# Flamingo block with routed experts: routing arithmetic and base rows moved into the eighth stage of a step

**Profile.** How to read it: one execution, slowest core, us unless ns; L and a number is a source line. 1 busy time by engine, 2 the same in 40 slices (tenths; PEclk the granted TensorE clock), 3 DMA queues, 4 the chain that set the end, 5 groups by cost and what they waited for, 6 DMA issues and landing times. The chain is left out here.

```text
span 1705.6 us, 33019 instructions
## 1 busy us (share of the span) xinstructions
PE 1482.6 (87%) x9936; PEld 936.1 (55%) x9936; DVE 976.2 (57%) x2345; ACT 807.1 (47%) x1845; POOL 932.4 (55%) x1153
## 2 busy tenths in 40 slices
PE   1966989999999989989989987942999999999997
PEld 0212344444444444444443443432999999999997
DVE  1826667677677677677677555522444444444443
ACT  0451755755755755755755753521333333333332
POOL 5276766678678678678678353221334334433443
PEclk9987999989989999999999988966999999999999
DMA  5545564556455555556455434116142443244211
GB/s 171 156 128 157 162 180 134 155 158 199 151 171 186 155 173 183 160 173 186 147 182 163 145 121 111 63 37 255 54 147 60 151 150 122 93 151 151 61 57 32
DMA packets 112509, 238.41 MB, mean 140 GB/s; under 512 B 20624, under 2 KB 74772, under 8 KB 110295
## 3 DMA queue, kind: packets, MB, share of 16 engines
q1 hardware_dynamic: 76198, 147.66, 28.4%
q0 software_dynamic: 22656, 78.48, 13.4%
q10 hardware_dynamic: 13488, 10.17, 2.2%
HBM read 144.14 MB, written 93.14 MB: 139 GB/s over the span
## 5 line engine op out<-in xcount | busy, mean ns | idle before, releaser
L811 DVE TENSOR_REDUCE neg<-max_ps 128x1 f32<-128x512 f32 (+3 forms) x1024 | 564.6, 585 | 297.9 <-PE max_ps L492 150.1
L680 ACT ACTIVATE probs<-key_ps 128x512 f32<-128x512 f32 (+3 forms) x1024 | 499.5, 520 | 348.8 <-PE key_ps L509 197.8
L489 PE MATMUL max_ps<-k_stack,q_stack 96*128 96x512 bf16 (+3 forms) x1024 | 365.4, 362 | 75.0 <-DVE neg L811 33.9
L506 PE MATMUL key_ps<-q_stack,k_stack 99*128 99x512 bf16 (+3 forms) x1024 | 356.1, 351 | 22.7 <-ACT probs L680 17.5
L489 PEld LDWEIGHTS max_ps<-k_stack,q_stack 96*128 96x128 bf16 x1024 | 102.2, 100 | 293.3 <-DVE neg L811 173.4
L506 PEld LDWEIGHTS key_ps<-q_stack,k_stack 99*128 99x128 bf16 x1024 | 101.6, 100 | 153.4 <-ACT probs L680 92.7
L1448 PE MATMUL y_ps<-weights,hidden_t 128*128 x1278 | 171.4, 290 | 4.8 <-issue 3.4
L1448 PEld LDWEIGHTS y_ps<-weights,hidden_t 128*128 128x128 f32 x1278 | 158.3, 194 | 6.7 <-issue 6.7
L1424 PE MATMUL gate_ps<-weights,rows_t 128*128 x852 | 156.2, 332 | 6.5 <-DMA weights<-w_split 5.3
L1348 DVE TENSOR_TENSOR hidden<-silu,up_ps 128x352 f32<-128x352 f32 x142 | 74.0, 521 | 137.4 <-PE up_ps L1424 137.4
L1424 PE MATMUL up_ps<-weights,rows_t 128*128 x852 | 148.4, 323 | 0.0
(11 more groups left out here) (182 smaller groups left out, 2115.8 us busy)
## 6 DMA issues: line engine op xcount, KB each, us to landing
w_split<-w_parts POOLq DMA_DIRECT2D x32, 704.0 KB
weights<-w_split SPq DMA_DIRECT2D x8, 2816.0 KB, 11.0
weights<-w_split SPq DMA_DIRECT2D x8, 1280.0 KB, 13.1
rows<-rows_in ACTq DMA_DIRECT2D x71, 129.0 KB
w_split<-w_parts POOLq DMA_DIRECT2D x16, 512.0 KB
kept_sb<-kept SPq DMA_DIRECT2D x16, 512.0 KB, 5.8
parts_cross_q<-parts_q SPq DMA_DIRECT2D x48, 128.0 KB
parts_cross_k<-parts_k SPq DMA_DIRECT2D x48, 128.0 KB
```

Of the source, the lines that this page charges most:

```text
L489: r = mm(ps[:, 0:keys], q_stack[g][0:KROWS, hd, qt * P:(qt + 1) * P], k_stack[g][0:KROWS, hd, 0:keys], start=True, stop=not own)
L506: r = mm(ps[:, q0:S], k_stack[g][0:KROWS + NEGROWS, hd, kt * P:(kt + 1) * P], q_stack[g][0:KROWS + NEGROWS, hd, q0:S], start=True, stop=no ...
L680: act.activation(probs[:, kt % 2, hd, q0:S], key_ps[j % 2][:, q0:S], ACT.Exp).then_inc(m["exp_done"], 1)
L811: v.tensor_reduce(neg[:, g % 2, hd, qt:qt + 1], max_ps[(n * 16 + j) % MAX_RING][:, 0:keys], op=ALU.max, axis=AX.X, negate=True).then_inc(m ...
```

**Starting point.**

- time, median of 3 runs: 1713.26 us (1711.63 to 1713.75)
- profiled execution: 1707.33 us, span 1705.6 us
- TensorE matmul busy: 1482.6 us (87%)
- VectorE busy: 976.2 us (57%)
- ScalarE busy: 807.1 us (47%)
- GpSimd busy: 932.4 us (55%)

**Reference program.**

```python
# x, ctx: (8, 512, 256), 16 heads of 16; 8 experts, hidden 704, top 2
x = x + tanh(g_xattn) * attention(layernorm(x), ctx, ctx)          # "cross", no mask
n = layernorm(x)                                                   # kept as xn
h = n + self_attention(rmsnorm(n, g1), wq, wk, wv, causal, rope) @ wo   # "own"
logits = rmsnorm(h, g2) @ w_router
topw, topi = top_k(softmax(logits), 2); topw /= topw.sum()
y = h + sum_k topw[k] * expert[topi[k]](rmsnorm(h, g2))            # silu(x wg) * (x wu) @ wd
out = x + tanh(g_ffn) * y
```

**Modification.** Three pieces of work of VectorE move: ranks from unit (6, 3, 2) to (7, 1, 2), positions from (6, 3, 3) to (7, 2, 0), weights from (6, 3, 3) to (7, 2, 2); stages count from zero, so stage 7 is the eighth. They now follow the work on x1 at (7, 0, 0) to (7, 1, 0). On GpSimd the two operations of the base rows move from the start of stage 6 to the `extra` of stage 7, behind the normalisation of x1.

```diff
-                    if at == (6, 3, 2) and past is not None:
+                    if at == (7, 1, 2) and past is not None:
 
                         aux_full(dve, "rank", past, 0)
                         step.wait(dve, m["hot_r"], past + 1)
...
                         v.tensor_tensor(where[:, :, :], where[:, :, :], regions, ALU.add).then_inc(m["rank_r"], 1)
                         step.wait(dve, m["rank_r"], past + 1)
-                    if at == (6, 3, 3) and past is not None:
+                    if at == (7, 2, 0) and past is not None:
                         for k in range(2):
                             r = v.tensor_tensor(picked[:, k, :, :], where[:, :, :], hot[:, k, :, :], ALU.mult)
                         chain.link(r)
                         chain.link(v.tensor_reduce(pos_f[:, :], picked[:, :, :, :].rearrange("p k t e -> p (k t) e"), op=ALU.add, axis=AX.X))
                         step.wait(dve, m["scat"], past * (2 * QT * 16))
                         chain.link(v.tensor_copy(pos_i[:, :], pos_f[:, :]))
-                    if at == (6, 3, 3) and past is not None:
+                    if at == (7, 2, 2) and past is not None:
                         step.wait(dve, m["gap_exp"], past + 1)
                         chain.link(v.tensor_scalar(mix[:, 1, :], e_gap[:, :], 1.0, None, ALU.add))
...
-                    if s == 6 and past is not None:
-
-                        step.wait(pool, m["base_st"], past * 16)
-                        aux_free(pool, "wo", past, DC - 1)
-                        step.wait(pool, m["kept_ld"], (past + 1) * 32)
-                        chain.link(g_.tensor_scalar(base[:, :, :], h[:, :, :], gate[:, 1:2], 0.0, ALU.mult, ALU.add))
-                        g_.tensor_tensor(base[:, :, :], base[:, :, :], kept[:, 0, :, :], ALU.add).then_inc(m["h_base"], 1)
...
                         normalise(1, xn, x1, r_1, "xn_done")
+                    if s == 7 and past is not None:
+
+                        step.wait(pool, m["base_st"], past * 16)
+                        aux_free(pool, "wo", past, DC - 1)
+                        step.wait(pool, m["kept_ld"], (past + 1) * 32)
+                        chain.link(g_.tensor_scalar(base[:, :, :], h[:, :, :], gate[:, 1:2], 0.0, ALU.mult, ALU.add))
+                        g_.tensor_tensor(base[:, :, :], base[:, :, :], kept[:, 0, :, :], ALU.add).then_inc(m["h_base"], 1)
```

**Outcome.** The kernel now needs 0.86% less time.

| | before | after |
|---|---|---|
| time, median | 1713.26 us (1703.86 to 1715.65, 5 runs) | 1699.03 us (1691.37 to 1704.42, 5 runs) |
| ratio | | 0.9914, interval 0.9891 to 0.9937 |
| profiled span | 1705.6 us | 1689.6 us |

The account below looks back on a forecast made before the run. VectorE, not TensorE, was taken to set the pace in the last quarter of the seventh stage and the eighth. A weighted 2.2 us times six steps is 13 us, so 1700 us was predicted, range 1687 to 1713.

Parts of the forecast that it names:

- What bounds the seventh and eighth stage: Last quarter of seventh stage and eighth: VectorE sets the pace; moving 2.4 us of small operations returns TensorE about 2 us per step.
- What the slow clock does: Behind the x1 work: a stretch at 1.2 GHz remains, leaving 1 to 2 us per step; if it disappears, about 4 us.
- the stretch at 1.2 GHz: TensorE's 7 us at granted clock 0.51 behind the x1 maxima, expected to remain a little later.
- the 2.2 us: Weighted gain per step, between 1 to 2 us if the slow stretch remains and about 4 us if it disappears.
- The base rows cost nothing: GpSimd's two base operations, about 3.6 us, fit its 3.76 us wait, cost little and take nothing from stage seven's path.
- The sum: Weighted 2.2 us in each of six steps with a batch to route and one ahead: 13 us gained.
- The way to the other side: Slow stretch wholly on eighth stage's products, base rows delaying splitting and loads over 1 us per step: 1720 us; slower, chance 0.12.

**Why the time was predicted well and its mechanism only in part.**

**What bounds the seventh and eighth stage.** The change moves three pieces of routing arithmetic on VectorE behind the work on x1 (the residual of the cross attention and its statistics), and on GpSimd the two operations of the base rows. The prediction said that VectorE sets the pace there, that 2.4 us of small routing operations stand ahead of the maxima TensorE waits for, and that moved behind the work on x1 they find room. That was right. With these moves of VectorE alone the kernel took 1691.84 us, where the kernel before took 1714.52 us beside it, ratio 0.9873 (0.9842 to 0.9905). This is the main cause of the gain: TensorE no longer starves behind the pile of small operations, and its clock no longer falls there.

**What the slow clock does.** The prediction expected the stretch at 1.2 GHz to stay, a little later, and 1 to 2 us per step to remain; it gave about 4 us as the value of its vanishing. This step was wrong. Before, TensorE was busy 1.99 us in the 4 us up to 871 us, and then ran 7 us at a granted clock of 0.51. After, it runs through the same work at 1.00, although the work on x1 still holds it up by 0.42 us at a time, where its longest wait was 1.48 us. The clock lost from 220 to 1020 us fell from 29.0 to 6.8 us, and the distance from the seventh to the eighth stage, taken between the copies of `out_t` that ScalarE makes once in each, from 16.07 to 11.77 us, so 4.3 us per step, about twice the 2.2 us that the sum used. It holds beyond the one traced execution: the mean granted clock of a whole launch was 0.939 to 0.948 in 13 executions of the kernel before, 0.948 to 0.956 in five of the whole change, 0.951 to 0.961 in four with VectorE's moves alone and 0.940 to 0.946 in ten with the base rows' move alone. The clock lost in a launch, its span times what the clock lacks to 1, has medians of 94, 81, 74 and 99 us in this order, so the clock makes up most of what was gained. The trigger was the pile: small operations and x1 work in one piece left TensorE idle for 2 of 4 us. With the base rows' move alone (1711.95 us) this pile stays and so does the fall, to 0.50. The Trainium skill, page "TensorE: Matmul & The Clock Gate", section "What's actually happening", says that a hardware monitor gates the array's clock between half and full rate by how busy the array has been; the trace agrees, with 0.51 behind the idle stretch and 1.00 where the idle is broken up. Not every fall is of this kind: in three of the six steps before the clock also fell right behind the seventh stage's copy of `out_t` (0.57 from 352 to 356 us), after 4 us in which TensorE was busy 3.97 us. Together they took 5.1 of the 29.0 us before, and the trace after has none; what sets them off is open, and their absence may be luck.

**The base rows cost nothing.** The prediction said that GpSimd's two operations for the base rows (3.6 us) just fit into its own wait of 3.76 us ahead of the splitting of the row maxima, that they should cost little, and that they take nothing from the path in the seventh stage. The fit was missed by about 2 us: in the step near 870 us the splitting begins after the change 14.30 us behind the eighth stage's copy of `out_t` and without idle time before it, against 11.40 us before. Row of the kernel after:

```profile
873.98 0.21 POOL L1101 TENSOR_SCALAR neg_parts<-neg 128x16 bf16<-128x16 f32 x1
```

That was without harm, as the negatives of the maxima were issued 16.8 to 18.0 us behind that copy, and 17.2 to 17.7 us before. But the step was wrong at two other places.

First, it missed what they did in their old place. While GpSimd added the base rows (860.81 to 863.16 us), VectorE's conversion of the expert numbers, 0.18 us by itself, took 2.07 us and ended at 863.19 us. The Trainium skill, page "SBUF — State Buffer", section "SBUF: two separate sides", says that VectorE and GpSimd share one port pair as an exclusive lock: where VectorE works in a two-port mode, or with two inputs in SBUF against a GpSimd operation that reads SBUF, whichever starts first holds the pair for its whole instruction and the other fully blocks. The trace agrees: GpSimd's addition started first, and the two ends lie 0.03 us apart. Moving the base rows frees the conversion. With the moves of VectorE alone the distance from the seventh to the eighth stage is 13.14 us in the five steps whose conversion took 2.04 to 2.05 us, and 11.78 us in the sixth, whose conversion took 0.21 us; in the whole change it is 11.77 us. Over six steps that is a mean of 1.2 us.

Second, it missed who waits for the base rows. SyncE's list has their store, with its wait, ahead of the next step's group loads (the queries and keys of the next groups of heads). With the rows some 20 us later in the step (near 870 us they end 26.1 us behind the seventh stage's copy of `out_t`, against 5.5 us before) SyncE waits for them at each step. Its waits from 220 to 1020 us, before and then after (us in total, times, longest):

```profile
SPq L431 <- POOL base_sb L1141: 5.3, 1, 5.3
```

```profile
SPq L431 <- POOL base_sb L1171: 63.8, 6, 24.9
```

In that step the wait took 8.0 us, and the group loads behind it were issued from 14.8 us behind the eighth stage's copy, against 10.2 us before. They then stand close to the stores of the rows kept for later and to the transfer of the negatives of the maxima. TensorE waits 7.0 us in all for the negatives, and loses clock behind one of these waits. With the store and its wait put one step later in the list, and everything else as in the whole change, the kernel took 1688.05 us against 1699.03 us, a ratio of 0.9834 (0.9813 to 0.9855) to the kernel before, and that wait of TensorE is gone. So the late store costs about 11 us of what the rest brings. A second store of 512 KB behind the first did not make it worse (1700.50 us), so it isn't the amount of data. Nor is it full DMA engines alone: behind the issue of the negatives their busy share was 1.0 to 1.1 in the kernel after (508 to 516 us), where TensorE waited, and 1.0 in the kernel before (512 to 520 us), where it did not. The base rows' move alone has the late store too, and TensorE waited 1.2 us in all; why the wait grows when both parts come together is open.

**The sum.** Six steps at 2.2 us gave 13 us, and 14 us were measured. That the number fits is luck, as two errors offset each other: twice the gain in the eighth stage, and 2.7 us per step given back in the first three stages of the next, of which the sum had nothing. Of that give-back 1.8 us lie in the distance from the first to the second stage, where TensorE waits for the negatives. The other 0.9 us, from the second to the third stage, are also there with the moves of VectorE alone (19.19 against 18.01 us). In the kernel after they lie mostly in two of the five steps (19.53 and 20.14 us, the others 18.2 us). In the first of the two TensorE waited 1.09 us for GpSimd's splitting. In the second there is another meeting of the two engines: a product on VectorE that takes 0.70 us by itself took 2.43 us beside GpSimd, and TensorE then waited 2.12 us and lost clock. Rows of the kernel after, VectorE, GpSimd, TensorE:

```profile
899.59 2.43 DVE L867 TENSOR_TENSOR with_cos<-flat_k,rope_sb 128x512 f32<-128x512 f32 x1
...
899.35 2.13 POOL L1053 TENSOR_TENSOR rest<-flat_q,parts_q 128x1024 f32<-128x1024 f32 x1
...
903.30 0.39 PE L489 MATMUL max_ps<-k_stack,q_stack 96*128 96x512 bf16 x1 [2.12 <-DVE neg L811]
```

The kernel before has this meeting too, up to 1.70 us long. How much of the 0.9 us it makes was read from the traces and not tried by itself.

**The way to the other side.** The prediction named two dangers that would bring 1720 us: a slow stretch that falls wholly on the eighth stage's products, and base rows that push the splitting of the maxima and the loads behind their store by over 1 us in each step. The first did not come. The second was real (about 2 us for the splitting, 1.8 us in the distance from the first to the second stage) but smaller than the gain.

**What to carry to other kernels.**

Small operations on the engine that feeds TensorE are worth more than their own time where they stand next to another piece of its work: 2.4 us moved gave 3.1 us per step here, because the clock no longer fell, and 4.3 us with the conversion freed too. Before work is moved on an engine that "has room", follow its result: the queue that waits for it in order may hold back loads that have nothing to do with it. And look at any VectorE operation that takes several times its usual duration for the GpSimd operation that ends at the same moment.

**What the runs showed that was not expected.**

A conversion of 128x32 numbers took 2.04 to 2.10 us or 0.18 us by whether GpSimd was adding 128x1024 numbers beside it. A transfer of 12 KB, issued at 503.96 us into busy queues, was waited for until 514.1 us, while the 512 KB store of the base rows took 3.1 us from issue to landing. And two parts of one change did not add up: alone they moved the ratio to 0.9873 and 0.9984, together to 0.9914. Last, the clock fell in three of six steps before where TensorE had been busy for 3.97 of the 4 us ahead.
